# A delta-rule attention block on eight cores: rounding left out, lists reordered, tail one turn sooner

### What does this kernel compute?

```python
x = x + 0.5 * ffn(layernorm(x))        # binarized 512x512 weight, plus a bias
x = x + attention(layernorm(x))        # below
x = x + 0.5 * ffn(layernorm(x))
# attention: 16 heads of 128
q, k, v = silu(causal depthwise conv of 4 taps(x @ W.T)) each
v_hat = k @ Wsv.T ; e = v_hat - v
s = [sqrt(sum e^2 + eps), sum |e|, 1 - cosine(v_hat, v)]
beta = sigmoid(mlp_b(s)) ; amp = mlp_a(s)
g = -exp(A_log) * softplus(k / |k| * amp + dt_bias)
per token: S *= exp(g);  S += k (v - k S) beta;  o = (q / sqrt(128)) S
o = o * rsqrt(mean o^2 + eps) * norm_w * sigmoid(x @ Wg1.T @ Wg2.T + bg2)
out = o @ Wo.T
```

### What was edited?

- `on_grid`, `rough_keys`, `rough_queries` and the roundings in `scale_up` are left out, with their four signals; what waited for `grid` now waits for `kp` and `qp` (the decayed keys and queries), what waited for `normal` waits for `scaled`.
- The lists of all four engines have another order, and other lags for some calls: 5 instead of 4 extra turns, `turn_o` and `gated` serve slot j - 5 instead of j - 4 and `normed` j - 5 instead of j - 3, `level_x6` now in the turn ahead of `correct6`, the fourth slice of the value projection in the turn after the other three. WIDE, the order in which the two wide banks are handed out, follows.
- The order of ScalarE's list changes how often `need_tables` loads.
- The tail's slots are 64 to 67.
- In `second_ffn` GpSimd adds the bias to x once the block is normed, and VectorE adds only the product.

```diff
-GRID = 1.5 * 2.0 ** -52
...
-WIDE = (("q", "project", 2), ("bc_c", "mix", 3), ("gate", "finish", 2), ("k", "project", 2), ("vT", "project", 2),
-        ("kT", "inverse", 2), ("bc_a", "mix", 2), ("v", "project", 1), ("oT", "finish", 4), ("qc", "project", 0),
-        ("vhat", "project", 2))
+WIDE = (("bc_c", "mix", 3), ("k", "project", 2), ("qc", "project", 1), ("gate", "finish", 2), ("q", "project", 2),
+        ("kT", "inverse", 2), ("vT", "project", 2), ("oT", "finish", 5), ("bc_a", "mix", 2), ("vhat", "project", 2),
+        ("v", "project", 1))
...
-            return slots - NU <= j < slots
+            return work <= j < work + NU
...
                 two = block_decay(i, l).rearrange("p (n two) -> p n two", two=2)
...
-                need(dve, scaled, scaled.at(j, l + 1))
-                on_grid(both, "normal")
-                if own("scores", j):
-                    need(dve, scaled_q, scaled_q.at(j, l + 1))
-                    on_grid(q, "normal_q")
...
@@ out_products, in the tail
-                    need(pe, amp, amp.upto(j - 1))
-                    need(pe, blogit, blogit.upto(j - 1))
+                    need(pe, amp, amp.upto(j))
+                    need(pe, blogit, blogit.upto(j))
...
@@ second_ffn
+            @block.gpsimd
+            def _(pool):
+                pool.wait_ge(S["bw_loaded"], 32)
+                for s in range(NU):
+                    pool.wait_ge(S["normed"], s + 1)
+                    pool.tensor_tensor(x[:, s, :], x[:, s, :], half_bias[:, :], ALU.add).then_inc(S["biased"], 1)
...
-                    then(dve.scalar_tensor_tensor(x[:, s, :], prod[s % 2][:, 0:W], 0.5, x[:, s, :], ALU.mult, ALU.add))
-                    if s == 0:
-                        dve.wait_ge(S["bw_loaded"], 32)
-                    dve.tensor_tensor(x[:, s, :], x[:, s, :], half_bias[:, :], ALU.add).then_inc(S["summed"], 1)
+                    dve.wait_ge(S["biased"], s + 1)
+                    dve.scalar_tensor_tensor(x[:, s, :], prod[s % 2][:, 0:W], 0.5, x[:, s, :], ALU.mult, ALU.add).then_inc(S["summed"], 1)
```

The four new lists in full, several calls to a line:

```
# GpSimd
+for j in range(slots + 5):
+    longer_decays(j - 2, 1); longer_decays(j - 2, 2); query_key(j - 1); longer_decays(j - 2, 3); place_inverse(j - 1);
+    soft_rest(j - 1); place_turned(j - 1); soft_add(j - 1); longer_decays(j - 2, 4); start_inverse(j);
+    decayed_q(j - 1); longer_decays(j - 2, 5); longer_decays(j - 2, 6); place_query_scores(j - 1);
+    longer_decays(j - 1, 0);
# TensorE
+for j in range(slots + 5):
+    project(j - 2, XV, (3,)); spread(j - 3, "bc_c", 0, coef, bc_c); write_state(j - 3, 3); correct6(j - 3);
+    out_products(j - 3, 4); products(j - 3, 6); level_x(j - 2, 1); project(j - 2, XK, (0,)); project_q_carry(j - 1);
+    gate_rows(j - 2); out_products(j - 3, 5); read_state(j - 2, 0); correct(j - 2, 1); project(j - 2, XK, (1,));
+    project(j - 2, XQ, (0,)); solve(j - 2, 0); out_products(j - 3, 6); products(j - 2, 0); level_x(j - 2, 2);
+    project(j - 2, XK, (2,)); project(j - 2, XK, (3,)); write_state(j - 2, 0); correct(j - 2, 2); products(j - 2, 1);
+    project(j - 2, XQ, (1,)); turn_features(j - 2); read_state(j - 2, 1); level_x(j - 2, 3); project(j - 2, XQ, (2,));
+    project(j - 2, XQ, (3,)); turn_k(j - 2); solve(j - 2, 1); correct(j - 2, 3); hidden(j - 2); products(j - 2, 2);
+    turn_v(j - 2); write_state(j - 2, 1); turn_o(j - 5); second_layer(j - 2); level_x(j - 2, 4); products(j - 2, 3);
+    spread(j - 2, "bc_a", 1, amp, bc_a); out_products(j - 2, 0); read_state(j - 2, 2); correct(j - 2, 4);
+    products(j - 2, 4); predict(j - 2); solve(j - 2, 2); out_products(j - 2, 1); level_x5(j - 2); token_sums(j - 2);
+    write_state(j - 2, 2); correct5(j - 2); project(j - 1, XV, (0,)); out_products(j - 2, 2); read_state(j - 2, 3);
+    project(j - 1, XV, (1,)); products(j - 2, 5); solve(j - 2, 3); project(j - 1, XV, (2,)); out_products(j - 2, 3);
+    level_x6(j - 2);
# ScalarE
+for j in range(slots + 5):
+    soft_relu(j - 3); soft_log(j - 3); square_predictions(j - 3); take_inverse5(j - 3); take_turned5(j - 3);
+    error_magnitudes(j - 3); take_w(j - 3, 3); decays(j - 3); take_x6(j - 3); take_raw(j - 2, XV);
+    take_inverse6(j - 3); o_squares(j - 3); take_level5(j - 3); normed(j - 5); take_level6(j - 3); take_x(j - 2, 1);
+    square_errors(j - 3); square_roots(j - 3); finish_root(j - 2); take_w(j - 2, 0); take_q_carry(j - 1);
+    take_x(j - 2, 2); silu_of(j - 2, XV); take_raw(j - 2, XK); gate_tanh(j - 2); take_x(j - 2, 3);
+    take_features(j - 2); take_raw(j - 2, XQ); take_w(j - 2, 1); take_k(j - 2); hidden_silu(j - 2);
+    silu_of(j - 2, XK); take_v(j - 2); square_k(j - 2); take_x(j - 2, 4); silu_of(j - 2, XQ); beta_exp(j - 2);
+    square_q(j - 2); soft_abs(j - 2); soft_exp(j - 2); take_w(j - 2, 2); take_x5(j - 2); square_values(j - 2);
# VectorE
+for j in range(slots + 5):
+    pick(j - 3, 4); right_side(j - 3, 3); coefficients(j - 3); take_sums(j - 3); softplus(j - 3); scale_up(j - 3, 5);
+    invert(j - 2, 0); turn_inverse(j - 2, 0); scaled_keys(j - 3); take_o(j - 3); new_state(j - 3, 3);
+    decayed_keys(j - 3); conv_tap(j - 2, XV, 0); finish_var(j - 2); pick_queries(j - 3, 5); scale_up(j - 3, 6);
+    pick_queries(j - 3, 6); right_side(j - 2, 0); invert(j - 2, 1); conv_tap(j - 2, XV, 1); turn_inverse(j - 2, 1);
+    conv_tap(j - 2, XV, 2); pick(j - 2, 0); scale_up(j - 2, 0); features(j - 3); new_state(j - 2, 0);
+    invert(j - 2, 2); turn_inverse(j - 2, 2); scale_up(j - 2, 1); add_out(j - 3); right_side(j - 2, 1);
+    conv_tap(j - 2, XK, 0); pick(j - 2, 1); conv_tap(j - 2, XK, 1); conv_tap(j - 2, XK, 2); invert(j - 2, 3);
+    conv_tap(j - 2, XQ, 0); turn_inverse(j - 2, 3); conv_tap(j - 2, XQ, 1); scale_up(j - 2, 2); new_state(j - 2, 1);
+    conv_tap(j - 2, XQ, 2); logits(j - 2); pick(j - 2, 2); scale_up(j - 2, 3); gated(j - 5); decay_logits(j - 2);
+    invert(j - 2, 4); pick(j - 2, 3); right_side(j - 2, 2); turn_inverse(j - 2, 4); scale_up(j - 2, 4);
+    soft_delta(j - 2); finish_scale(j - 2); gate_norm(j - 4); errors(j - 2); new_state(j - 2, 2); agreements(j - 2);
```

More of the change, by code:

```diff
@@ L1129, in turn_o @@
                 mm.then_inc(Sm["o_turn"], 1)
-            for j in range(slots + 4):
-                products(j - 3, 5)
-                level_x6(j - 3)
-                solve(j - 3, 3)
+            for j in range(slots + 5):
+                project(j - 2, XV, (3,))
+                spread(j - 3, "bc_c", 0, coef, bc_c)
+                write_state(j - 3, 3)
+                correct6(j - 3)
+                out_products(j - 3, 4)
+                products(j - 3, 6)
+                level_x(j - 2, 1)
+                project(j - 2, XK, (0,))
+                project_q_carry(j - 1)
+                gate_rows(j - 2)
@@ L1167, in _ @@
                 out_products(j - 2, 0)
-                spread(j - 2, "bc_a", 1, amp, bc_a)
-                correct(j - 2, 3)
-                products(j - 2, 2)
-                solve(j - 2, 1)
+                read_state(j - 2, 2)
+                correct(j - 2, 4)
+                products(j - 2, 4)
+                predict(j - 2)
+                solve(j - 2, 2)
+                out_products(j - 2, 1)
+                level_x5(j - 2)
+                token_sums(j - 2)
+                write_state(j - 2, 2)
@@ L1915, in _ @@
-                invert(j - 1, 2)
+                agreements(j - 2)
     clear(nc, Sm.values())
```

334 lines of the change are left out of this document (151 added, 183 removed).

### Where does the old version spend its time?

One profiled execution on the slowest core, in us unless ns is written; L12 is line 12 of the kernel. 1 busy time (PEld: TensorE's weight loads), 2 busy tenths in 40 slices (PEclk: granted clock), 3 DMA queues, 4 the chain that ended last, 5 costly groups with the idle time before them and its releaser, 6 DMA issues. The chain is left out here.

```text
span 2133.1 us, 100511 instructions; the slowest of 8 cores (2100.3 to 2133.1 us)
## 1 busy us (share of the span) xinstructions
PE 1981.3 (93%) x40520; PEld 1341.1 (63%) x40520; DVE 1798.6 (84%) x5563; ACT 1686.7 (79%) x5000; POOL 656.7 (31%) x1173
## 2 busy tenths in 40 slices
PE   6978999999999999999999999999999999999988
PEld 3435666666666666666666666666666666666653
DVE  7748989999899989898999987899999969897723
ACT  3368888898889888888989896988888868987412
POOL 4113323333332324333323332333233323332300
PEclk9989999999999999999999996999999979998699
DMA  5000000000000000000000000000000000002001
GB/s 152 1 16 18 3 19 4 19 4 6 17 4 20 4 19 3 19 3 19 4 20 4 3 20 3 19 4 19 4 20 3 19 5 3 3 3 83 5 1 44
DMA packets 15987, 33.90 MB, mean 16 GB/s; under 512 B 2716, under 2 KB 5544, under 8 KB 15144
## 3 DMA queue, kind: packets, MB, share of 16 engines
q1 hardware_dynamic: 15240, 26.17, 3.8%
q10 hardware_dynamic: 288, 1.31, 0.2%
HBM read 25.11 MB, written 2.36 MB: 13 GB/s over the span
## 5 line engine op out<-in xcount | busy, mean ns | idle before, releaser
L837 PE MATMUL h_ps_wide<-yT,wqkv 128*128 128x512 f32 x1152 | 626.8, 643 | 5.2 <-PEq L86 2.0
L1202 ACT ACT_TABLE_LOAD x321 | 411.8, 1283 | 5.8
L770 POOL TENSOR_TENSOR h_del<-h_u,h_del 128x512 f32<-128x512 f32 x64 | 109.3, 1708 | 910.3 <-DVE h_del L1660 910.3
L1708 DVE TENSOR_SCALAR h_keys<-h_keys 128x512 f32<-128x512 f32 (+2 forms) x640 | 268.5, 434 | 11.6
L1742 DVE TENSOR_TENSOR h_keys<-h_keys,h_decay_up 128x512 f32<-128x512 f32 x384 | 262.7, 684 | 10.1 <-PE h_ps_high L962 4.7
L837 PEld LDWEIGHTS h_ps_wide<-yT,wqkv 128*128 128x128 f32 x1152 | 189.6, 198 | 71.1 <-issue 58.9
L962 PEld LDWEIGHTS h_ps_low<-h_keys 128*32 128x32 f32 x6656 | 121.9, 118 | 108.3 <-issue 83.7
L962 PE MATMUL h_ps_low<-h_keys 128*32 128x16 f32 (+1 forms) x6656 | 154.3, 197 | 20.4 <-issue 12.5
L1550 DVE SCALAR_TENSOR_TENSOR h_v<-raw,conv_tab,h_v 128x512 f32<-128x512 f32 x192 | 146.3, 762 | 11.5 <-ACT h_v L1229 10.8
L1257 ACT ACTIVATE h_unread<-h_sq_e 128x128 f32<-128x128 f32 x512 | 153.3, 313 | 0.3
L975 PEld LDWEIGHTS h_ps_bt<-h_T,lower 32*32 32x32 f32 x8192 | 92.9, 111 | 84.7 <-DVE h_T L1773 43.2
(11 more groups left out here) (235 smaller groups left out, 4741.7 us busy)
## 6 DMA issues: line engine op xcount, KB each, us to landing
wqkv<-in_wq SPq DMA_DIRECT2D x16, 256.0 KB, 2.7
wqkv<-in_wk SPq DMA_DIRECT2D x16, 256.0 KB, 3.1
wqkv<-in_wv SPq DMA_DIRECT2D x16, 256.0 KB, 3.8
yT<-in_wo SPq DMA_DIRECT2D x1, 4096.0 KB, 13.6
f_x<-in_x SPq DMA_DIRECT2D x2, 1024.0 KB, 12.1
f_w<-in_ffn_w SPq DMA_DIRECT2D x4, 256.0 KB, 4.3
f_x<-in_x SPq DMA_DIRECT2D x4, 256.0 KB, 7.3
x<-in_x SPq DMA_DIRECT2D x1, 1024.0 KB, 15.7
```

The lines of the kernel that those rows point to most:

```text
L837: mm = pe.matmul(out[:, :], M["wqkv"][:, n % 2, x, t * P:(t + 1) * P], M["yT"][:, t, i * TT:(i + 1) * TT], start=(t == 0), stop=(t == sh.k ...
L1202: nc.scalar.preload_act_table_set(name)
L1708: dve.tensor_scalar(x, x, GRID, GRID, ALU.add, ALU.subtract).then_inc(Sm[signal], 1)
```

### How fast was the old version?

| | us |
|---|---|
| median of 3 runs | 2151.74 (2136.8 to 2152.09) |
| the profiled execution, its own time | 2135.71 |
| its span, first to last instruction, core 5 | 2133.1 |
| spans of the eight cores | 2100.3 to 2133.1 |
| mean granted TensorE clock of the cores | 0.935 to 0.955 of full |

### What did the forecast say?

Bound: three in-order engines, each 90 to 95% full. Turns 131, drain 22 and bias 0.7 sum to 154 us less: 2151.74 to 1998 us, forecast range 1950 to 2050 (chance 0.63), wider range 1942 to 2082.

### What happened to the run time?

New time over old: 0.9277, so faster.

The kernel after takes 1988.33 us (median of 6 runs) against 2139.95 us for the kernel before on the same chip (6 runs): ratio **0.9277**, 95% interval 0.9216 to 0.9337. The forecast was 1998 of 2151.74 us, a ratio of 0.9286.

A forecast was written before the change was run, and what follows sets the result against it.

The forecast's parts named there:

- Turns: The 64 turns of the instruction lists: from 28.74 to 26.7 us each, 131 us less in all.
- The floor: TensorE's own work in a turn, summed from start-to-start distances of its instructions: 25.9 us.
- waits: TensorE's waits at hand-overs that stay tight in the new lists: 0.5 us a turn, bounds 0 and 2.0.
- the clock: Time lost a turn to falls of TensorE's clock to 1.2 GHz: 0.3 us, bounds 0 and 0.7.
- Rounding: 640 VectorE instructions of 434 ns go: 268.5 us in all, 4.2 us of VectorE a turn.
- Loads: ScalarE's table loads: three a turn for five, 128 fewer of 321, 2.6 us of ScalarE a turn.
- The order: New engine lists: 1.8 us of work behind the level-6 product removes most of TensorE's 1.3 us wait before its correction.
- Drain: Stretch of 153.6 us after the last projection: output projection one turn sooner, 22 us less, bounds 5 and 35.
- Bias: Closing layer: VectorE's addition leaves the last chain, 0.7 us less; GpSimd's addition in its place is hidden.
- Rival 4: ScalarE's table loads stay at five a turn because a set is asked for out of turn: about 2060 us; chance 0.03.
- rival 2: Small products and turnings between last key projection and prediction let the clock fall every turn: 2216 us; chance 0.05.

The follow-up runs named there:

- Experiment 6: Kernel after with the level-6 product moved back to one group of state products ahead of its correction; ratio 0.9358 to the kernel before.
- experiment 2: Kernel before, with its order, five table loads a turn and tail, but the rounding left out; ratio 0.9850 to the kernel before.
- Experiment 7: Kernel after with the output projection one turn later, where it was before; ratio 0.9321 to the kernel before.
- experiment 9: Kernel after with the 4 MB output-weight load in eight pieces and the last gate weights issued ahead of it; ratio 0.9281 to the kernel before.
- experiment 3: Kernel after with another function set loaded ahead of each silu and sqrt load, two more loads a turn; ratio 1.0220 to the kernel before.

### Why was the prediction right, point by point?

- *Total*: 1998 forecast, ratio 0.9286; measured 0.9277. The profiled execution took 1989.0 us where 1982 was forecast.
- *Turns*: 131 us less forecast, 138.6 measured; 26.7 us a turn forecast, 26.58 measured. But the terms in it offset each other, so that it came out so close is luck. The floor was 25.9 and is about 25.4 (the rest, above); waits were 0.5 and are 0.73; the clock was 0.3 and is 0.90 on the profiled core, over my upper bound of 0.7. (These three are of the 63 longer turns, 27.08 us in sum.) The median core, at 26.85, is nearer to the forecast in its clock as well: from 135 to 1811 us it is low for 60 us, against 92 on the profiled one, with 142 and 200 before.
- *Rounding*: 268.5 us of VectorE forecast, 217.8 measured (1580.8 busy, not 1530). The mis-sized step is the use of durations: a rounding lasts 0.43 us but the next instruction starts 0.34 us behind its start, and such overlaps count once in busy time. 0.34 x 640 = 218 us.
- *Loads*: 193 forecast, 195 there; ScalarE 1520 and 1513.5. The drain of 1380 ns beside each load in the Trainium skill, "ScalarE: Activation LUTs", "What ACT_TABLE_LOAD costs", isn't seen in the runs either: with two loads added (1122.28 + 1.28, next at 1123.58) the activation starts 0.02 us behind the load.
- *The order*: I put the end of the level-6 wait down to what now stands between product and correction, and to a ScalarE that is less full. The wait went, as forecast. Experiment 6 shows that with three loads the distance isn't needed for it (a turn without it is 0.36 us longer), the kernel with two loads added shows that in the new order a lighter ScalarE isn't needed, and experiment 2 that the wait stays where both are missing.
- *Rounding and loads as separate savings*: I took 4.2 and 2.6 us a turn out of two engines and let TensorE's floor decide. That either alone would bring so little I didn't say: in the old order with five loads, leaving out the rounding is worth 1.5%, and the new order without it but with five loads is 2.2% slower than the kernel before. It is what the runs show first.
- *Drain*: 22 us forecast within 5 to 35, 7.4 measured, and of the median core's 9.2 us the earlier output projection is worth 3. The failed step: "45 of 153.6 us are waits and low clock. I take half". From the last projection matmul to the closing layer the median core was idle for 17 us and at the low clock for 58, half of which is 29: 46 us, as I had it. After, it is idle for 18 us and at the low clock for 36: still 36 us. The low time did shrink, though one long piece of it stays (34 us on both profiled cores, now until the output products start at 1850). The waits did not shrink, and half of them was in my term. Experiment 7 shows why the earlier output projection gives little: with it one turn later the median core is idle for 14 us and at the low clock for 58. So it wins 11 us in clock, of which 4 go into waits and 4 into the rest. The longest waits of TensorE on the profiled core are now those for the right-hand sides (5.3 us) and for the last gated output (2.4 us). The load of the output weights, or what waited behind it, costs some 7 us that I took for hidden (experiment 9).
- *Bias*: the closing layer takes 30.3 us on both profiled cores, but on the median core it went from 30.29 to 29.69 us, and is 29.56 in experiment 7, which has the new addition too: about the 0.7 us of the forecast.
- *Rival 4* put five loads at 2060 us; experiment 3 gives a ratio of 1.022, some 2190. It left out what rival 2 describes. *Rival 2*, a clock that falls in each turn, decides from 5.8 us of low clock a turn by my sum: the kernel with two loads added has 7.5, and is slower than before. The mechanism was right and its trigger wrong: not a stretch of transposes. Most falls of that kernel, 208 of 342 on its eight cores, come close behind a stop of 0.8 us or more; what brings the others is not shown. In the kernel after, transposes of values and keys run in that stretch in turns without a fall: the row of 1186.68 to 1210.84 has a clock of 1.00. The Trainium skill's rule in "TensorE: Matmul & The Clock Gate", "Part 4: PE-mode transpose", that the full clock doesn't engage for transposes, isn't borne out where they stand between other matmuls.

### What carries over to other kernels?

Where several in-order engines are each over 90% full, taking work off one of them shows little (1.5% here) until the others are relieved too; price such edits together, and expect the last one to bring most. In a kernel near TensorE's bound, read the granted clock beside the waits. One stop of 1 us was followed by a low stretch that cost 8.5 us, and somewhat more than every second stop has a fall behind it; idle time alone told the wrong order of two kernels (94 us idle and slower, 106 us idle and faster). Slack showed no edge here: each us put back on VectorE or ScalarE cost 0.4 to 0.8 us at first and 1 to 1.6 us next.

### What did the runs show of the hardware that was not expected?

- The clock stays at 1.2 GHz for 17 us in which TensorE is busy 17.00 of 17.00 us (experiment 3), and for 34 us of smaller products behind the last projection. Being busy by the profile does not bring it back at once.
- TensorE stops for 1.2 to 2.2 us at the same instructions of the program in three kernels, with a burst of DMA beside it or without any. Each stop without releaser of 0.8 us or more ends 2.2 to 2.9 us after a 16 KB packet of the instruction queue has started (78 of 78 in the kernel after).
- Of two table loads of the same set directly behind each other only one stands in the trace (x195 for the 320 asked). With activations between them, the load of a set already loaded does run: in experiment 3 that at 1120.99 asks for the set that the one at 1118.89 brought, and takes 1.28 us again.
- Beside 1.2 and 2.4 GHz the granted clock also stood at 0.81 of full, for 112 to 153 us near the start, on some cores of five kernels. A turn in it was 0.3 us longer than the others on the median of these cores (from 0.5 us shorter to 0.9 longer).
